# Ending the first attention bank by bank, and storing both projection halves before reading rows

## The chip, the cores and the metric

The kernel runs on the 8 cores of one Trainium2 chip. Two cores share one batch element and each runs the whole program for it up to the second attention; no core waits for another. The metric is the device time in microseconds (us) of the slowest core. Three runs of the kernel before gave 515.87, 495.91 and 498.15 us, with a median of 498.15; the profiled execution is a further one.

## The reference, cut to what matters

The whole is two layers of an early-fusion model on sequences of 709 tokens and 256 channels. The change lies in the first layer's differential attention: 32 query heads of 16 channels (eight groups of four that share one key and value head), a causal softmax, pairs of heads subtracted, and two projections by the same matrix with a transpose and a reshape between them.

```python
scores = jnp.einsum('bhqd,bhkd->bhqk', q, k) / math.sqrt(HD)
scores = jnp.where(causal, scores, -jnp.inf)
aw = jax.nn.softmax(scores, axis=-1)
aw = aw.reshape(Bx, NQ, 2, Sx, Sx)
aw = aw[:, :, 0] - lam * aw[:, :, 1]
attn = jnp.einsum('bhqk,bhkd->bhqd', aw, v) * (1.0 - LAMBDA_INIT)
attn = jnp.transpose(attn, (0, 2, 1, 3)).reshape(Bx, Sx, Hx)
y = attn @ Wproj
y = jnp.transpose(y, (0, 2, 1)).reshape(Bx, Sx, Hx)
return y @ Wproj
```

## The kernel before, in words

The program is a row of stages with a barrier between them: embedding, the q/k/v projection, the first attention (`stage_heads`), its output projection (`stage_proj`), a feed-forward layer, the second attention and a second feed-forward layer. Each engine runs its own written order of instructions, and semaphores tie the engines together. Here PE is the matmul engine, DVE and ACT read its results out of PSUM, POOL does masks and small additions, and SP issues the DMAs.

`stage_heads` goes through eight groups of four heads, one group in each `period(g)`. Within a period PE computes scores twice: into `psA`, three PSUM banks, from which DVE takes row maxima (`maxima`), and, with those maxima folded in, into `psB`, from which ACT writes exponentials `e` (`s_exp` counts them, 20 for a group). Keys lie across partitions and queries along columns in `e`. For causality POOL clears the upper triangle of the six diagonal blocks (`affine_select`, line 1056), each over the four heads at once, after all of the group's exponentials. One period later PE multiplies `e` by the values (`pv`, line 1288) in ten pieces: pieces 0 to 3 fill PSUM bank 0 of `psO` (512 queries), pieces 4 to 9 bank 1 (197 queries). The pieces 0, 1, 2, 3, 8 and 9 hold a diagonal block and wait for its mask.

What comes out has heads across partitions and must be turned. In the period after that DVE copies the two banks of `psO` to `oT` (`o_copy`, line 1173), PE turns them by transposes (`turn_o`, line 1248: four blocks of half 0, two of half 1) into `psM`, a single bank that the queries, keys and maxima use too, DVE divides by the softmax sums (`o_out`: reciprocal 1184, coefficient 1186, product 1190, into `w`), and POOL adds the pairs of heads into `att` (`add_pairs`, line 1042). So the loops run to `NG + 2` periods: 8 and 9 hold no scores, only the last groups' values, turns and outputs. Groups are numbered from 0; 6 and 7 are the last two.

`stage_proj` turns `att` (line 1450), multiplies by `Wproj` (line 1456), and gets `yT`, the output with channels across partitions, in two halves of 128 channels. SP stores each half to a scratch array in HBM (line 1384) and reads it back as rows of 256, which is the reference's reshape (line 1392): tiles 0 and 1 lie within the first half, tiles 2 to 5 need the second. Each tile is then turned (line 1467), copied by ACT (1441), multiplied by `Wproj` again (1475) and added to the residual by DVE (1425).

## Time and profile before

| What | Value |
|---|---|
| median of 3 runs (lowest to highest) | 498.15 us (495.91 to 515.87) |
| profiled execution: its own time / span of its slowest core (core 2) | 496.04 us / 494.3 us |
| busy share of the span: PE, DVE, ACT, POOL | 81%, 71%, 61%, 36% |
| core 2: masks of the last group begin | 243.25 us |
| core 2: last pair addition of the first attention begins | 253.27 us |
| core 2: first / second half of the projection's output stored from | 261.80 / 266.15 us |

Times count from the first instruction of a core. The shares are means over stages with very different limits, so a change at a stage's end is read from the instructions in order of time around it. There a row gives the start, the time from the first start to the last end of a run of like instructions, and in brackets how long the engine was idle before it and who released it. "SPq" is SP's DMA issue, and "PEld" PE's weight load. A float32 matmul of this kernel shows as two records, so a piece of four heads is eight.

### The profile page before, as it was taken

The numbers are of one execution on the slowest core, as the hardware profiler recorded it, in microseconds if no ns is written. First come the engines' busy times: TensorE is split into PE (matmuls) and PEld (weight loads), VectorE is DVE, ScalarE is ACT, GpSimd is POOL, SyncE is SP. The second block draws the span as 40 slices with busy tenths as digits, with TensorE's granted clock in tenths as the row PEclk, the third lists the DMA queues.
The fourth block names the chain that finished last, engine by engine and source line by source line (L and its number), as shares of the span: only waits on it lengthen the run. The fifth ranks groups of instructions, "written<-read, shape, count | busy, mean of one in ns | idle before, by whom it ended". The sixth has DMA issues, their size and how long they took to land. (4 is left out here: it accounts for less than half of the span.)

```text
span 494.3 us, 9424 instructions; the slowest of 8 cores (491.1 to 494.3 us)
## 1 busy us (share of the span) xinstructions
PE 398.5 (81%) x3280; PEld 256.9 (52%) x3283; DVE 350.4 (71%) x1161; ACT 301.0 (61%) x582; POOL 176.8 (36%) x311
## 2 busy tenths in 40 slices
PE   0797985979899898898866567479999999999244
PEld 0485653544554454544343424378777777775113
DVE  3678894898898988978342697676666566664695
ACT  1367771897887887978501568515556654575374
POOL 7100058634737539303340025143344333431000
PEclk9965895799999999999977789879999999999657
DMA  8891165547730000000003000020000000000000
GB/s 177 203 309 23 66 103 108 58 48 202 172 63 1 3 3 2 0 3 2 1 1 112 7 1 0 1 53 1 3 2 0 2 1 2 0 2 1 1 1 32
DMA packets 65969, 21.84 MB, mean 44 GB/s; under 512 B 53939, under 2 KB 63562, under 8 KB 65922
## 3 DMA queue, kind: packets, MB, share of 16 engines
q1 hardware_dynamic: 64650, 19.77, 18.3%
q10 hardware_dynamic: 1272, 1.48, 1.3%
q8 instruction: 26, 0.43, 0.4%
q14 instruction: 21, 0.17, 0.1%
HBM read 17.76 MB, written 3.48 MB: 43 GB/s over the span
## 5 line engine op out<-in xcount | busy, mean ns | idle before, releaser
L1100 ACT ACTIVATE heads_e<-heads_psB 128x512 f32<-128x512 f32 (+3 forms) x160 | 85.8, 559 | 24.7 <-PE heads_psB L1271 22.9
L2109 ACT ACTIVATE attn_e<-attn_masked_scores,attn_negm 128x709 f32<-128x709 f32 (+5 forms) x96 | 58.4, 610 | 47.8 <-DVE attn_negm L2156 47.6
L1271 PE MATMUL heads_psB<-heads_qT,heads_kT 98*128 98x197 bf16 (+2 forms) x320 | 56.9, 268 | 8.0 <-ACT heads_e L1100 7.9
L2156 DVE CUSTOM_DVE_ANT_0 attn_masked_scores<-attn_psS,attn_mask 128x709 f32<-128x709 f32 (+5 forms) x96 | 49.4, 560 | 19.4 <-PE attn_psS L2245 9.1
L1152 DVE CUSTOM_DVE_ANT_0 heads_masked<-heads_psA,raw_mask 128x454 bf16<-128x454 f32 (+3 forms) x128 | 50.8, 423 | 13.9 <-PE heads_psA L1260 13.7
L1260 PE MATMUL heads_psA<-heads_kT,heads_qT 96*128 96x454 bf16 (+6 forms) x256 | 56.6, 305 | 1.5 <-ACT heads_qT L1076 1.0
L1288 PE MATMUL heads_psO<-heads_e,heads_v 128*32 128x197 f32 (+5 forms) x640 | 50.1, 371 | 1.4 <-POOL heads_e L1056 1.4
L1147 DVE TENSOR_REDUCE heads_mpart<-heads_psA 128x1 f32<-128x512 f32 x64 | 41.4, 652 | 3.2 <-PE heads_psA L1260 3.1
L1056 POOL TENSOR_SCALAR_AFFINE_SELECT heads_e<-heads_e 128x512 f32<-128x512 f32 (+1 forms) x48 | 27.3, 607 | 40.0 <-ACT heads_e L1100 40.0
L1271 PEld LDWEIGHTS heads_psB<-heads_qT,heads_kT 98*128 98x128 bf16 x320 | 26.7, 99 | 26.9 <-ACT heads_qT L1080 10.5
L1260 PEld LDWEIGHTS heads_psA<-heads_kT,heads_qT 96*128 96x128 bf16 (+1 forms) x256 | 20.0, 103 | 29.7 <-DVE heads_mpart L1147 14.1
L1076 ACT ACTIVATE heads_qT<-heads_psM 96x768 bf16<-96x768 bf16 x32 | 25.6, 801 | 9.5 <-PE heads_psM L1235 9.5
L1080 ACT ACTIVATE heads_qT<-heads_psM 2x710 bf16<-2x710 bf16 x32 | 24.2, 755 | 2.8 <-PE heads_psM L1242 1.9
L1903 POOL TENSOR_TENSOR attn_q_rest<-raw_raw,attn_q_upper 128x710 fp32r<-128x710 f32 x7 | 11.8, 1691 | 39.0 <-DVE attn_q_upper L1898 39.0
L1152 DVE CUSTOM_DVE_ANT_0 heads_masked<-heads_psA,raw_mask,heads_mpart 128x128 bf16<-128x128 f32 x64 | 24.3, 380 | 0.0
L1288 PEld LDWEIGHTS heads_psO<-heads_e,heads_v 128*32 128x32 f32 x640 | 16.7, 108 | 13.4 <-issue 10.0
L2285 PE MATMUL attn_psP<-all_wv,raw_raw 128*128 128x128 f32 x192 | 23.5, 279 | 0.0
L2285 PEld LDWEIGHTS attn_psP<-all_wv,raw_raw 128*128 128x128 f32 x192 | 22.1, 192 | 2.5 <-ACT raw_raw L2117 2.2
L2249 PE MATMUL attn_psS<-raw_raw 64*128 64x454 f32 (+3 forms) x128 | 20.5, 414 | 1.9 <-DVE attn_negm L2156 1.9
L1042 POOL TENSOR_TENSOR all_att<-heads_w 128x128 f32<-128x128 f32 (+1 forms) x16 | 6.2, 387 | 42.6 <-DVE heads_w L1190 42.6
L2297 PE MATMUL attn_psO<-attn_e,attn_vp 128*64 128x355 f32 (+5 forms) x168 | 18.9, 344 | 0.0
L1235 PE MATMUL heads_psM<-all_ident,raw_stack 128*96 128x128 bf16 x192 | 17.3, 230 | 0.9 <-DVE heads_kT L1177 0.9
(387 smaller groups left out, 963.3 us busy)
## 6 DMA issues: line engine op xcount, KB each, us to landing
front_w<-in_L_ffn_w SPq DMA_DIRECT2D x2, 1024.0 KB, 17.1
q_scratch<-qkv_o SPq DMA_DIRECT2D x6, 256.0 KB, 2.1
raw_raw<-q_scratch SPq DMA_DIRECT2D x32, 48.0 KB, 3.6
front_w<-in_L_ffn_w_gate SPq DMA_DIRECT2D x1, 1024.0 KB, 17.9
front_w<-in_L_ffn_w_up SPq DMA_DIRECT2D x1, 1024.0 KB, 19.9
front_w<-in_L_ffn_w_down SPq DMA_DIRECT2D x1, 1024.0 KB, 17.2
all_wc<-in_L_attn_Wc SPq DMA_DIRECT2D x1, 1024.0 KB, 10.8
all_wq<-in_L_attn_Wq SPq DMA_DIRECT2D x2, 512.0 KB, 11.6
```

The costliest lines, as they stand in the source:

```text
L1056: pool.affine_select(out=block, in_=block, compare_op=ALU.is_ge, fill=0.0, base=0, pattern=[[0, QH], [1, min(P, cols)]], channel_multiplie ...
L1076: act.activation(qT[0:96, r, :], psQ[0:96, 0:TP], ACT.Copy).then_inc(s_qT, 1)
L1080: act.activation(qT[96:98, r, 0:T + 1], psMb[96:98, 0:T + 1], ACT.Copy).then_inc(s_mT, 1)
L1100: act.activation(e[:, s, r, B_AT[u]:B_AT[u] + B_COLS[u]], psB[:, (r + u) % 2, 0:B_COLS[u]], ACT.Exp, scale=HD ** -0.5).then_inc(s_exp, 1)
L1147: last = dve.tensor_reduce(far, scores, AX.X, ALU.max, negate=True)
L1152: last = dve.tensor_tensor_reduce(masked[0:rows, M_AT[i]:M_AT[i] + cols], scores, mask[0:rows, end - cols:end], -1.0, far if k0 else 3e38, ...
L1260: last = pe.matmul(psA[0:rows, bank, at:at + cols], qT[0:96, r, Q_AT[i]:Q_AT[i] + rows], kT[0:96, s, k0:k0 + cols], start=True, stop=True)
L1271: last = pe.matmul(psB[:, (r + u) % 2, at:at + cols], kT[:, s, j * P:(j + 1) * P], qT[:, r, q0:q0 + cols], start=True, stop=True)
L1288: last = pe.matmul(psO[32 * r:32 * r + 32, bank, c0:c0 + cols], v[:, s, j, :], e[:, s, r, at:at + cols], start=(j == 0), stop=final)
L2109: act.activation(e[0:rows, s, hh, E_AT[j]:E_AT[j] + w], masked[0:rows, u % 4, 0:w], ACT.Exp, bias=negm[0:rows, s, u:u + 1], scale=-1.0, ac ...
L2156: dve.tensor_tensor_reduce(masked[0:rows, u % 4, 0:w], psS[0:rows, b0:b0 + w], mask[0:rows, K_AT[j]:K_AT[j] + w], -1.0, 3e38, ALU.add, ALU ...
L2285: last = pe.matmul(psP[:, t * P:(t + 1) * P], xT[:, c, t * P:(t + 1) * P], w_pair(wv, c, m), start=(c == 0), stop=(c == DC - 1))
```

## The change

For the last two groups the turned outputs no longer share one bank. Group 6's half 1 goes to bank 0 of `psA`, group 7's halves to banks 1 and 2; only group 6's half 0 stays in `psM`. `s_pv` now counts twice a group, once for each bank of `psO`, and `o_copy` waits for each bank by itself. PE's loop ends with period 7; behind it both turns of group 6 are written ahead of group 7's values, and the turn of group 7's half 0 comes right behind piece 7. DVE's loop ends with period 8, and group 7's two halves follow as copy, output, copy, output. POOL masks the last group's heads 0 to 2 after their 15 exponentials and head 3 after the last five, under two semaphores, and PE waits for both. In the projection SP issues both stores and only then the six reads.

The first place is PE at the end of the first attention; `heads_psO` are the values, `heads_oT` the copies that are turned. Before:

```order
L1271 MATMUL heads_psB<-heads_qT,heads_kT 128x197
L1288 MATMUL heads_psO<-heads_e,heads_v 32x512 [waits heads_oT_ready,heads_diagonal_cut,heads_exps,heads_v_copied]
...
L1248 MATMUL heads_psM<-all_identf,heads_oT 128x128 [waits heads_oT_ready]
L1248 MATMUL heads_psM<-all_identf,heads_oT 128x128 x3
L1288 MATMUL heads_psO<-heads_e,heads_v 32x197 x12
L1248 MATMUL heads_psM<-all_identf,heads_oT 128x128 [waits heads_oT_ready,heads_o_read]
L1248 MATMUL heads_psM<-all_identf,heads_oT 128x128
L1288 MATMUL heads_psO<-heads_e,heads_v 32x197 x4
...
L1248 MATMUL heads_psM<-all_identf,heads_oT 128x128 [waits heads_oT_ready,heads_o_read]
L1248 MATMUL heads_psM<-all_identf,heads_oT 128x128 x3
L1248 MATMUL heads_psM<-all_identf,heads_oT 128x128 [waits heads_oT_ready,heads_o_read]
```

And PE at the same place now:

```order
L1264 MATMUL heads_psM<-all_identf,heads_oT 128x128 [waits heads_o_read,heads_maxed,heads_oT_ready,heads_mT_ready,heads_qT_ready]
L1264 MATMUL heads_psM<-all_identf,heads_oT 128x128 x3
L1264 MATMUL heads_psA<-all_identf,heads_oT 128x128 [waits heads_oT_ready]
L1264 MATMUL heads_psA<-all_identf,heads_oT 128x128
L1306 MATMUL heads_psO<-heads_e,heads_v 32x512 [waits heads_diagonal_cut_first_heads,heads_oT_ready,heads_diagonal_cut,heads_exps,heads_v_copied]
...
L1306 MATMUL heads_psO<-heads_e,heads_v 32x197 x16
L1264 MATMUL heads_psA<-all_identf,heads_oT 128x128 [waits heads_oT_ready]
L1264 MATMUL heads_psA<-all_identf,heads_oT 128x128 x3
...
L1264 MATMUL heads_psA<-all_identf,heads_oT 128x128 [waits heads_oT_ready]
L1264 MATMUL heads_psA<-all_identf,heads_oT 128x128
```

Group 6's two turns moved from between the value pieces to ahead of them, group 7's first turn moved from behind all pieces to behind the eighth (the 16 matmuls of pieces 4 to 7), and the waits for `o_read`, DVE's last reading of `psM`, are gone from all turns but the first.

The second place is SP in the projection. Before:

```order
L1384 DMA y_scratch<-proj_yT 128x709 [waits proj_yT_ready0]
L1392 DMA proj_z<-y_scratch 128x256 [waits proj_y_stored0]
L1392 DMA proj_z<-y_scratch 128x256
L1384 DMA y_scratch<-proj_yT 128x709 [waits proj_yT_ready1]
L1392 DMA proj_z<-y_scratch 128x256 [waits proj_y_stored1]
L1392 DMA proj_z<-y_scratch 128x256 x2
```

SP at the same place now:

```order
L1416 DMA y_scratch<-proj_yT 128x709 [waits proj_yT_ready0]
L1416 DMA y_scratch<-proj_yT 128x709 [waits proj_yT_ready1]
L1426 DMA proj_z<-y_scratch 128x256 [waits proj_y_stored0]
L1426 DMA proj_z<-y_scratch 128x256
L1426 DMA proj_z<-y_scratch 128x256 [waits proj_y_stored1]
L1426 DMA proj_z<-y_scratch 128x256 x2
```

The second store moved past the wait for the first store's landing and past the first two reads.

The third place is POOL's masks of the last group, now (before, six instructions of four heads stood there behind one wait):

```order
L1046 TENSOR_TENSOR all_att<-heads_w 128x2x32 [waits heads_o_read]
L1060 AFFINE_SELECT heads_e<-heads_e 128x3x128 [waits heads_exps]
L1060 AFFINE_SELECT heads_e<-heads_e 128x3x128 x4
L1060 AFFINE_SELECT heads_e<-heads_e 128x3x69
L1060 AFFINE_SELECT heads_e<-heads_e 128x128 [waits heads_exps]
L1060 AFFINE_SELECT heads_e<-heads_e 128x128 x4
L1060 AFFINE_SELECT heads_e<-heads_e 128x69
```

Six instructions became twelve, and the first six moved ahead of the wait for the last head's exponentials.

```diff
--- before.py
+++ after.py
@@ -786,6 +786,8 @@
 PIECES_AT = [0, 0, 4, 7, 10]
 PV_STEP = 1
 M_STEP = 3
+
+TURN_BEHIND = 7
 
 
 MASK_AT = BANK_COLS - P
@@ -1008,13 +1010,15 @@
         psM = k.ps(ctx, "psM", [P, 512], F32)
         psQ = psMb = psM[:, :].bitcast(BF16)
 
+        turned = lambda g, half: {(NG - 2, 1): psA[:, 0, :], (NG - 1, 0): psA[:, 1, :], (NG - 1, 1): psA[:, 2, :]}.get((g, half), psM)
+
         s_lt, s_le, s_coef = sem("lam_step"), sem("lam_exp"), sem("coef_ready")
         s_init, s_initv = sem("constants_pool"), sem("constants_dve")
         s_vc = sem("v_copied")
         s_K, s_kT, s_Q, s_qT, s_M, s_mT = sem("k_turned"), sem("kT_ready"), sem("q_turned"), sem("qT_ready"), sem("m_turned"), sem("mT_ready")
         s_A, s_max, s_mh, s_mS = sem("scoresA"), sem("maxed"), sem("m_high"), sem("mS_ready")
         s_B, s_exp, s_pv, s_oT, s_oturn, s_on = sem("scoresB"), sem("exps"), sem("pv"), sem("oT_ready"), sem("o_turned"), sem("o_read")
-        s_sel = sem("diagonal_cut")
+        s_sel, s_sel3 = sem("diagonal_cut"), sem("diagonal_cut_first_heads")
         s_rc1, s_rc2, s_att = sem("recip"), sem("coefs"), sem("att_written")
 
         with nc.Block() as block:
@@ -1049,16 +1053,26 @@
                     s = g % 2
                     if 1 <= g <= NG:
 
-                        pool.wait_ge(s_exp, 20 * g)
-                        for piece in DIAGONAL:
-                            _, _, cols, at = PIECES[piece]
-                            block = e[:, 1 - s, :, at:at + min(P, cols)]
-                            pool.affine_select(out=block, in_=block, compare_op=ALU.is_ge, fill=0.0, base=0,
-                                               pattern=[[0, QH], [1, min(P, cols)]], channel_multiplier=-1).then_inc(s_sel, 1)
+                        def cut(r0, r1, signal):
+                            for piece in DIAGONAL:
+                                _, _, cols, at = PIECES[piece]
+                                block = e[:, 1 - s, r0:r1, at:at + min(P, cols)]
+                                pool.affine_select(out=block, in_=block, compare_op=ALU.is_ge, fill=0.0, base=0,
+                                                   pattern=[[0, r1 - r0], [1, min(P, cols)]], channel_multiplier=-1).then_inc(signal, 1)
+
+                        if g < NG:
+                            pool.wait_ge(s_exp, 20 * g)
+                            cut(0, QH, s_sel)
+                        else:
+
+                            pool.wait_ge(s_exp, 20 * g - 5)
+                            cut(0, QH - 1, s_sel3)
+                            pool.wait_ge(s_exp, 20 * g)
+                            cut(QH - 1, QH, s_sel)
                     if g < NG:
                         pool.wait_ge(front.s_raw[g], 96)
                         if g >= 2:
-                            pool.wait_ge(s_pv, g - 1)
+                            pool.wait_ge(s_pv, 2 * g - 2)
                         pool.tensor_tensor(v[:, s, :, 0:HD], raw[:, g, :, 5, :], zero[:, :].unsqueeze(2).to_broadcast([P, NT, HD]), ALU.add).then_inc(s_vc, 1)
                     if g + 2 < NG:
                         pool.wait_ge(s_Q, 4 * g + 4)
@@ -1088,7 +1102,7 @@
                 def period(g):
                     s = g % 2
                     if g >= 2:
-                        act.wait_ge(s_pv, g - 1)
+                        act.wait_ge(s_pv, 2 * g - 2)
                     for r in range(QH):
                         n = 4 * g + r
                         if n == 3:
@@ -1167,8 +1181,7 @@
 
                 def o_copy(g, half):
 
-                    if half == 0:
-                        dve.wait_ge(s_pv, g + 1)
+                    dve.wait_ge(s_pv, 2 * g + half + 1)
                     c0, c1 = ((0, 512), (512, T))[half]
                     dve.tensor_copy(oT[:, c0:c1], psO[:, half, 0:c1 - c0]).then_inc(s_oT, 1)
 
@@ -1179,7 +1192,7 @@
                 def o_out(g, s, half):
 
                     for c0, c1 in (((0, 4), (4, 6))[half],):
-                        o = psM[:, 0:(c1 - c0) * P].rearrange("p (c r d) -> p c r d", r=QH, d=32)
+                        o = turned(g, half)[:, 0:(c1 - c0) * P].rearrange("p (c r d) -> p c r d", r=QH, d=32)
                         dve.wait_ge(s_oturn, 2 * g + half + 1)
                         dve.reciprocal(rc[:, 0, c0:c1, :], o[:, :, :, 16]).then_inc(s_rc1, 1)
                         dve.wait_ge(s_rc1, 2 * g + half + 1)
@@ -1219,8 +1232,11 @@
                         if n == 4:
                             lambda_factors()
 
-                for g in range(NG + 2):
+                for g in range(NG + 1):
                     period(g)
+                for half in range(2):
+                    o_copy(NG - 1, half)
+                    o_out(NG - 1, (NG - 1) % 2, half)
 
             @block.tensor
             def _(pe):
@@ -1245,7 +1261,7 @@
                 def turn_o(g, half):
                     c0, c1 = ((0, 4), (4, 6))[half]
                     for c in range(c0, c1):
-                        last = pe.transpose(psM[:, (c - c0) * P:(c - c0 + 1) * P], oT[:, c * P:(c + 1) * P], k.identf[:, :])
+                        last = pe.transpose(turned(g, half)[:, (c - c0) * P:(c - c0 + 1) * P], oT[:, c * P:(c + 1) * P], k.identf[:, :])
                     last.then_inc(s_oturn, 1)
 
                 def a_tile(n, r, s, u):
@@ -1281,13 +1297,15 @@
                         if g >= 1:
                             pe.wait_ge(s_oT, 2 * g)
                     if q0 == j * P:
+                        if g == NG - 1:
+                            pe.wait_ge(s_sel3, DIAGONAL.index(piece) + 1)
                         pe.wait_ge(s_sel, NT * g + DIAGONAL.index(piece) + 1)
                     bank, c0 = q0 // 512, q0 % 512
                     final = piece == len(PIECES) - 1 or PIECES[piece + 1][1] // 512 != bank
                     for r in range(QH):
                         last = pe.matmul(psO[32 * r:32 * r + 32, bank, c0:c0 + cols], v[:, s, j, :], e[:, s, r, at:at + cols],
                                          start=(j == 0), stop=final)
-                    if piece == len(PIECES) - 1:
+                    if final:
                         last.then_inc(s_pv, 1)
 
                 turn_k(0, 0)
@@ -1342,8 +1360,23 @@
                             pe.wait_ge(s_oT, 2 * (g - 2) + r)
                             turn_o(g - 2, r - 1)
 
-                for g in range(NG + 2):
+                for g in range(NG):
                     period(g)
+
+                pe.wait_ge(s_qT, 4 * NG)
+                pe.wait_ge(s_mT, 4 * NG)
+                pe.wait_ge(s_max, 4 * NG * AU)
+                pe.wait_ge(s_on, 2 * (NG - 3) + 2)
+                for half in range(2):
+                    pe.wait_ge(s_oT, 2 * (NG - 2) + half + 1)
+                    turn_o(NG - 2, half)
+                for piece in range(len(PIECES)):
+                    pv(NG - 1, (NG - 1) % 2, piece)
+                    if piece == TURN_BEHIND:
+                        pe.wait_ge(s_oT, 2 * NG - 1)
+                        turn_o(NG - 1, 0)
+                pe.wait_ge(s_oT, 2 * NG)
+                turn_o(NG - 1, 1)
 
 
 Y_PIECES = ((0, 512), (512, T))
@@ -1379,9 +1412,10 @@
             def _(sp):
                 flat = k.ys[0:T, :].rearrange("t n -> (t n)").rearrange("(c p t) -> p c t", c=DC, p=P)
                 for c in range(DC):
-
                     sp.wait_ge(s_yT[c], len(Y_PIECES))
                     sp.dma_start(flat[:, c, :], yT[:, c, :]).then_inc(s_st[c], 16)
+                for c in range(DC):
+
                     sp.wait_ge(s_st[c], 16)
                     for t in range(TILES):
                         if (t >= Z_EARLY) != (c > 0):
```

## Rows read from the trace of the kernel before

**Rows 1.** The view of all cores: span and mean granted TensorE clock.
```profile
core 2: 494.3 us, clock 0.900
```

**Rows 2.** Instructions in order of time, core 2, first attention's end: start, us, engine, line, operation.
```profile
240.31 0.32 POOL L1042 TENSOR_TENSOR all_att<-heads_w 128x64 f32<-128x64 f32 x1 [3.06 <-DVE heads_w L1190]
...
241.96 0.96 DVE L1173 COPY heads_oT<-heads_psO 128x512 f32<-128x512 f32 x2 [1.73 <-PE heads_psO L1288]
...
243.25 3.41 POOL L1056 TENSOR_SCALAR_AFFINE_SELECT heads_e<-heads_e 128x512 f32<-128x512 f32 x6 [2.63 <-ACT heads_e L1100]
...
244.04 2.36 PE L1288 MATMUL heads_psO<-heads_e,heads_v 128*32 128x512 f32 x32 [1.43 <-POOL heads_e L1056]
...
246.93 1.21 PE L1288 MATMUL heads_psO<-heads_e,heads_v 128*32 128x197 f32 x24
...
248.07 0.44 PE L1248 MATMUL heads_psM<-all_identf,heads_oT 128*128 128x128 f32 x2
...
248.44 1.00 PE L1288 MATMUL heads_psO<-heads_e,heads_v 128*32 128x197 f32 x24
...
249.50 0.96 DVE L1173 COPY heads_oT<-heads_psO 128x512 f32<-128x512 f32 x2 [0.22 <-PE heads_psO L1288]
...
250.34 0.63 PE L1248 MATMUL heads_psM<-all_identf,heads_oT 128*128 128x128 f32 x4 [0.91 <-DVE heads_oT L1173]
...
251.50 0.42 DVE L1190 TENSOR_TENSOR heads_w<-heads_psM,heads_rc 128x256 f32<-128x256 f32 x1
...
251.98 0.44 PE L1248 MATMUL heads_psM<-all_identf,heads_oT 128*128 128x128 f32 x2 [1.02 <-DVE heads_w L1190]
...
253.27 0.32 POOL L1042 TENSOR_TENSOR all_att<-heads_w 128x64 f32<-128x64 f32 x1 [0.81 <-DVE heads_w L1190]
```

**Rows 3.** Groups by line and form, core 2, same stretch: busy us, mean ns | idle before.
```profile
L1056 POOL TENSOR_SCALAR_AFFINE_SELECT heads_e<-heads_e 128x512 f32<-128x512 f32 x5 | 3.0, 637 | 2.6 <-ACT heads_e L1100 2.6
...
L1056 POOL TENSOR_SCALAR_AFFINE_SELECT heads_e<-heads_e 128x276 f32<-128x276 f32 x1 | 0.5, 463 | 0.0
...
L1173 DVE COPY heads_oT<-heads_psO 128x197 f32<-128x197 f32 x1 | 0.4, 353 | 0.0
```

**Rows 4.** Instructions in order of time, core 2, the projection stage.
```profile
261.80 0.34 SPq L1384 DMA_DIRECT2D y_scratch<-proj_yT  x1
...
263.82 0.34 ACT L1438 ACTIVATE proj_yT<-proj_psY 128x197 f32<-128x197 f32 x1 [2.05 <-PE proj_psY L1456]
...
265.29 0.82 SPq L1392 DMA_DIRECT2D proj_z<-y_scratch  x2
...
266.15 0.43 SPq L1384 DMA_DIRECT2D y_scratch<-proj_yT  x1
...
268.73 2.08 PE L1475 MATMUL proj_psY<-all_wp,proj_zT 128*128 128x256 f32 x4
...
269.08 1.62 SPq L1392 DMA_DIRECT2D proj_z<-y_scratch  x4
...
271.14 0.69 PE L1467 MATMUL proj_psT<-all_identf,proj_z 128*128 128x128 f32 x2 [0.34 <-DMA proj_z<-y_scratch]
...
271.62 1.91 PE L1475 MATMUL proj_psY<-all_wp,proj_zT 128*128 128x256 f32 x4
```

**Rows 5.** Table by stretch, core 2: PE, PEld, DVE, ACT, POOL busy, PEclk, DMA share, GB/s.
```profile
254.90:260.20 5.30, 5.28 (x16) 3.68 (x17) 1.23 (x2) 0.81 (x1) 4.32 (x9) 0.50 0.01 2
...
262.00:264.00 2.00, 1.78 (x7) 0.90 (x5) 0.81 (x3) 0.18 (x1) 0.00 (x0) 1.00 0.47 182
```

**Rows 6.** Instructions in order of time, core 1, the projection stage.
```profile
256.75 0.34 SPq L1384 DMA_DIRECT2D y_scratch<-proj_yT  x1
...
259.14 0.81 SPq L1392 DMA_DIRECT2D proj_z<-y_scratch  x2
...
265.76 0.69 PE L1467 MATMUL proj_psT<-all_identf,proj_z 128*128 128x128 f32 x2 [1.41 <-DMA proj_z<-y_scratch]
```

**Rows 7.** Instructions in order of time, core 0, the projection stage.
```profile
269.97 1.03 PE L1475 MATMUL proj_psY<-all_wp,proj_zT 128*128 128x256 f32 x4
```


## The prediction

> **What bounds the kernel now.** I read the view of all cores first: core 2 is the slowest, with a span of 494.3 us [rows 1], so times below are core 2's unless another is named. No engine is full over the whole span, so I went straight to the instructions in order of time where the change lies. At the first attention's end [rows 2] the reader is to see a chain that goes through four engines one after the other. POOL masks the last group from 243.25, right when ACT's last exponential releases it. PE multiplies by the values from 244.04 to 249.44, one stream of which two pieces are turns of group 6. Only then does DVE copy (249.50), PE turn (250.34), DVE divide (its product ends 251.50 + 0.42 = 251.92), PE turn again (251.98) and POOL add (253.27). The second turn waited 1.02 us for DVE's product, because both halves go through one PSUM bank. So this end is bound by latency, not by an engine, and everything behind it waits at a barrier. In the projection [rows 4] SP is the thing to watch: the second half is ready at 263.82 + 0.34 = 264.16, but its store is issued at 266.15, since SP waits for the first store (261.80 to 265.29) and issues two reads. PE then waits only 0.34 us for the third tile, because the first two keep it busy with a slow clock: 2.08 us for a product that takes 1.03 where the clock is full [rows 4, 7].
>
> **The change, step by step.**
>
> Masks. POOL is busy with a pair addition until 240.31 + 0.32 = 240.63 [rows 2], then it can cut three heads. One cut of 512 elements takes 637 ns and one of 276 takes 463 [rows 3], a line of 0.74 ns for an element over 260 ns. By it 384 elements take 0.54, 207 take 0.41 and 128 take 0.35. The six cuts before took 3.41 with 5 x 0.637 + 0.463 = 3.65 of durations, so they overlap by 0.05 each. The three-head cuts come to about 5 x 0.54 + 0.41 - 0.25 = 2.9 and end at 243.5. That is 0.3 behind the last exponential, so POOL is late next: the first one-head cut ends at 243.5 + 0.35 = 243.9. Before, the first four-head cut ended at 243.25 + 0.64 = 243.89. I take **0.0**. If three heads cost as much as four (3.41), the values start 0.5 later; if the cost were all by the element (2.56), 0.45 earlier. Behind the first piece POOL was no limit and is none: PE's stream of 2.36 us shows idle time only ahead of it.
>
> Group 6's turns. The copies of group 6 end at 241.96 + 0.96 = 242.92, and PE has nothing to do from there to 244.04. The two turns take 0.63 + 0.44 = 1.07 [rows 2], so they fit into what was idle. The stream of values loses 246.40 to 246.93 and 248.07 to 248.44, together 0.9. If that cover is gone (a late copy), they cost up to these 0.9 again. POOL's additions for group 6 now come behind twelve cuts instead of six, while PE is in the values; nobody waits for them but the barrier.
>
> Group 7. Bank 0 is full at 244.04 + 2.36 = 246.40, and DVE's copy of it runs beside pieces 4 to 7. Six pieces of bank 1 take 1.21 + 1.00 = 2.21 [rows 2], four 1.47, so the first turn starts at 246.40 + 1.47 = 247.87. From a first turn's start to the end of DVE's product are 251.92 - 250.34 = 1.58: 249.45. Then DVE copies bank 1, 0.35 [rows 3], and PE begins 0.15 later (before: 249.50 + 0.69 of the large copy to 250.34): 249.95. The last values are long done by then: 247.87 + 0.6 for the turn + 0.74 for two pieces = 249.2. From the second turn's start to POOL's last addition are 253.27 - 251.98 = 1.29: 251.24. Against 253.27 that is **-2.0**, with bounds of -1.5 and -2.5 by the masks.
>
> Clock at the projection's start. There PE runs 5.30 us at a granted clock of 0.50 [rows 5], after a stretch from 249.44 in which it did 1.07 of work. Now it rests about 1.8 us less ahead of the same work. The ends are 0 (it falls as before) and -2.65 (no half clock at all). The rest stays mostly idle, which is nearest to the first; I take **-0.4**.
>
> Stores. The second store is issued at 264.16 instead of 266.15. It took 269.08 - 266.15 = 2.9 to be seen, the first 3.5 [rows 4], so the reads go out at 267.1 to 267.7 instead of 269.08 and the third tile lands, 2.06 behind, at 269.2 to 269.8. PE is not free before 268.73 + 2.08 = 270.81. So of two microseconds only the 0.34 that PE waited are gained, **-0.34**; on core 1 the same wait is 1.41 [rows 6]. What comes next is PE at half clock. Core 0 had its full clock back for the second product (1.03 against 1.91 [rows 7, 4]). If core 2's comes back as early, the second product gains 0.9 and two turns about 0.25 each; the ends are 0 and -1.4, and I take **-0.3**, nearer to core 2's own rows.
>
> Here a row and a rule of the Trainium skill differ in what they would make of this step. The first store's bytes move between 262 and 264, at 182 GB/s [rows 5], while SP saw it done only at 265.29; bytes of a second store issued at 264.16 would be over by about 266.4, and reads issued at 265.29 would barely meet them. The page "DMA: Bandwidth & Descriptors" of the Trainium skill, section "Queues, rings and completion order", says that on each DMA engine descriptors are consumed in ring order, which speaks against putting a large store ahead of the reads. By it the first tiles would come later wherever the two are issued close together. That is the first rival.
>
> Extra semaphore counts and waits cost nothing I can see: PE's new waits stand before work that starts later anyhow.
>
> Sum: 0.0 - 2.0 - 0.4 - 0.34 - 0.3 = **-3.0**. Against the profiled execution's 496.04 that is 493.0; against the median, 2.1 higher, 495.1. I take a base of 496.6, a quarter of the way from the one to the other, since the lowest run, 495.91, lies beside the profiled one, and forecast **493.6**. The rivals go from the same base.
>
> **Rivals.**
>
> *The reads queue behind the second store, and the projection gains nothing.* On core 1 the first store is seen after 259.14 - 256.75 = 2.39 [rows 6]; the second half is ready 264.16 - 261.80 = 2.36 behind the first store's issue [rows 4]. There SP issues the store (0.43) just ahead of the reads, and its bytes (up to 1.3) go first. The first tile comes up to 1.7 late, which eats the 1.41 and the clock's gain. For: core 1's rows. Against: core 2's 3.5 leaves room. Only the -2.0 stays: **494.6**, and 494.0 to 496.2 by the two bases.
>
> *The clock comes back early at both places* (core 0's row at the second, half of the 2.65 at the first): -2.0 - 1.3 - 0.34 - 1.4 = -5.0: **491.6**.
>
> *Slower.* The same 1.7 fall on the slowest core, PE rests longer, and the clock stays at half for all six products of rows. Four that I hold to be at full speed then take 1.91 instead of 1.03, +3.5. With -2.0 + 1.7 + 3.5 the time is 3.2 above, **499.8**. It decides where the second half is ready no later than the first store is seen. Against: PE works without a gap once tiles are there, and on core 0 it had the clock back within one product.
>
> *It does not do what it says*: the first turn behind piece 7 waits for a late copy, or the three-head cuts run no earlier than the rest. Then values, turn and division follow each other as before: **496.6**.
>
> **Numbers.** Chances: forecast 0.55, reads behind the store 0.2, early clock 0.12, slower 0.06, no effect 0.07. The range has to hold the forecast by either base with its bounds (from 496.04 - 5.0 = 491.0 to 498.15 - 1.5 = 496.7), the first rival and the fourth: **491.0 to 497.5**. A change of 2% (10 us) is about what a measurement of this kernel can tell from none; no case here reaches it, so faster 0.03, within 0.95, slower 0.02.
>
> **What would show it.** Right: group 6's turns stand before the values; the values' stream is one piece of some 5 us with one turn inside; POOL's last addition begins about 8.0 us behind the last exponential instead of 10.0 (243.25 to 253.27); the second store is issued within 0.1 of the second half being ready; PE shows no wait ahead of the third tile. Wrong: the first values start more than 0.3 later after the last exponential than now (masks), reads that land more than 2.5 behind their issue (ring order), or a granted clock of 0.5 for more of the projection than before.

## The result, and the profile after

The changed kernel took 503.34 us, the median of 11 runs (492.48 to 533.11); the kernel before, run with it, 506.43 (11 runs, 495.91 to 529.29). In most runs of either kernel some of the cores had a lower granted clock and took some per cent longer, which lifts both medians; the ratio is taken over the other runs and is **0.9892 [0.985, 0.9934]**. So the change gains about 1%, less than the 2% that count as faster. The median of 503.34 lies 6 us above the top of my range, 497.5, while the three runs that the ratio uses, 492.48, 493.94 and 494.21, lie around the forecast of 493.6, in part by luck (see the part on the median below).

The profiled execution of the changed kernel took 500.67 us. The view of its cores (span, mean granted TensorE clock) says which of them can be read:

```profile
core 0: 498.7 us, clock 0.870
core 1: 499.0 us, clock 0.863
core 2: 490.0 us, clock 0.901
...
core 4: 490.6 us, clock 0.903
```

Cores 0 and 1 had the lower clock. What follows is read on cores 2 to 7; core 2 answers to [rows 1], 494.3 us at 0.900.

The first attention's end on core 2, in order of time (start, us, engine, line, operation, idle before and its releaser):

```profile
237.14 0.32 POOL L1046 TENSOR_TENSOR all_att<-heads_w 128x64 f32<-128x64 f32 x1 [3.06 <-DVE heads_w L1203]
...
237.41 4.24 POOL L1060 TENSOR_SCALAR_AFFINE_SELECT heads_e<-heads_e 128x384 f32<-128x384 f32 x12
...
238.51 1.51 ACT L1114 ACTIVATE heads_e<-heads_psB 128x453 f32<-128x453 f32 x3 [0.17 <-PE heads_psB L1287]
...
239.32 0.63 PE L1264 MATMUL heads_psM<-all_identf,heads_oT 128*128 128x128 f32 x4
...
239.78 0.38 PE L1264 MATMUL heads_psA<-all_identf,heads_oT 128*128 128x128 f32 x2
...
240.57 3.70 PE L1306 MATMUL heads_psO<-heads_e,heads_v 128*32 128x512 f32 x64 [0.41 <-POOL heads_e L1060]
...
243.00 0.69 DVE L1186 COPY heads_oT<-heads_psO 128x512 f32<-128x512 f32 x1 [1.44 <-PE heads_psO L1306]
...
244.20 0.66 PE L1264 MATMUL heads_psA<-all_identf,heads_oT 128*128 128x128 f32 x4
...
244.79 0.66 PE L1306 MATMUL heads_psO<-heads_e,heads_v 128*32 128x197 f32 x16
...
245.40 0.42 DVE L1203 TENSOR_TENSOR heads_w<-heads_psA,heads_rc 128x256 f32<-128x256 f32 x1
245.74 0.35 DVE L1186 COPY heads_oT<-heads_psO 128x197 f32<-128x197 f32 x1
...
246.15 0.44 PE L1264 MATMUL heads_psA<-all_identf,heads_oT 128*128 128x128 f32 x2 [0.70 <-DVE heads_oT L1186]
...
247.44 0.32 POOL L1046 TENSOR_TENSOR all_att<-heads_w 128x64 f32<-128x64 f32 x1 [1.08 <-DVE heads_w L1203]
```

Of the kernel before, core 2, two rows of the same view are needed beside those ahead of the prediction, ACT's last exponentials and the first tile's turn in the projection:

```profile
241.67 1.51 ACT L1100 ACTIVATE heads_e<-heads_psB 128x453 f32<-128x453 f32 x3 [0.17 <-PE heads_psB L1271]
...
267.60 1.09 PE L1467 MATMUL proj_psT<-all_identf,proj_z 128*128 128x128 f32 x4 [3.81 <-DMA proj_z<-y_scratch]
```

ACT's last exponential ends at 238.51 + 1.51 = 240.02 now and ended at 241.67 + 1.51 = 243.18 before; every time of this stage is counted from there. POOL's twelve cuts now begin 2.6 us ahead of it, in one stretch with nothing between three heads and the fourth. Group 6's turns stand ahead of the values, in PE's idle time. The values begin 240.57 - 240.02 = 0.55 behind the last exponential (before 244.04 - 243.18 = 0.86 [rows 2]) and are one stream with one turn in it. POOL's last addition begins 7.42 behind it (before 10.09).

The projection on core 2:

```profile
255.06 2.72 SPq L1416 DMA_DIRECT2D y_scratch<-proj_yT  x2
...
257.08 0.34 ACT L1472 ACTIVATE proj_yT<-proj_psY 128x197 f32<-128x197 f32 x1 [2.05 <-PE proj_psY L1490]
...
258.20 5.29 SPq L1426 DMA_DIRECT2D proj_z<-y_scratch  x6
...
262.17 1.09 PE L1501 MATMUL proj_psT<-all_identf,proj_z 128*128 128x128 f32 x4 [5.12 <-DMA proj_z<-y_scratch]
...
263.30 2.07 PE L1509 MATMUL proj_psY<-all_wp,proj_zT 128*128 128x256 f32 x4
...
265.17 0.63 PE L1501 MATMUL proj_psT<-all_identf,proj_z 128*128 128x128 f32 x2
...
265.60 1.47 PE L1509 MATMUL proj_psY<-all_wp,proj_zT 128*128 128x256 f32 x4
```

Against [rows 4], the third tile's turn (265.17) waits for nothing any more. But the wait ahead of the first tile has grown from 3.81 to 5.12: it is turned 262.17 - 255.06 = 7.11 behind the first store's issue, where it was 267.60 - 261.80 = 5.80.

Single cores differ by more than the effects, so I took the same segments on every core of a profile but those with the lower clock. Means in us; the first segment runs from the last exponential's end to the projection's first transpose:

| Profile (cores) | heads' end | to first store | first store to first tile | first to third tile | third tile to last residual sum | rest of program |
|---|---|---|---|---|---|---|
| before (8) | 11.98 | 6.64 | 5.17 | 4.06 | 7.49 | 217.1 |
| after (6) | 9.08 | 6.50 | 6.60 | 3.02 | 7.10 | 216.4 |
| after again, e3 (8) | 9.08 | 6.70 | 5.82 | 3.00 | 7.32 | 218.3 |

Before, the heads' end took 11.75 on six cores, 11.98 on core 6 and 13.38 on core 0. I compare with 11.75.

### The profile page after: what moved, and what is told of

It reads as the page before. It is cut to its first block and busy times, and to the rows that moved or that the text cites. A ratio compares the mean times of both kernels' runs of the same rounds, so it can differ in the third digit from the quotient of the medians.

```text
span 499.0 us, 9437 instructions; the slowest of 8 cores (487.5 to 499.0 us)
## 1 busy us (share of the span) xinstructions
PE 412.0 (83%) x3283; PEld 261.7 (52%) x3283; DVE 348.6 (70%) x1161; ACT 300.3 (60%) x582; POOL 177.9 (36%) x317
## 5 line engine op out<-in xcount | busy, mean ns | idle before, releaser
L1287 PE MATMUL heads_psB<-heads_qT,heads_kT 98*128 98x197 bf16 (+2 forms) x320 | 62.0, 289 | 4.0 <-ACT heads_e L1114 3.9
L1276 PE MATMUL heads_psA<-heads_kT,heads_qT 96*128 96x454 bf16 (+6 forms) x256 | 61.8, 329 | 1.2 <-ACT heads_qT L1090 1.0
L1306 PE MATMUL heads_psO<-heads_e,heads_v 128*32 128x197 f32 (+5 forms) x640 | 55.0, 401 | 0.4 <-POOL heads_e L1060 0.4
L1060 POOL TENSOR_SCALAR_AFFINE_SELECT heads_e<-heads_e 128x512 f32<-128x512 f32 (+5 forms) x54 | 28.1, 560 | 41.3 <-ACT heads_e L1114 41.3
L1287 PEld LDWEIGHTS heads_psB<-heads_qT,heads_kT 98*128 98x128 bf16 x320 | 28.7, 104 | 25.7 <-ACT heads_qT L1094 9.0
L1276 PEld LDWEIGHTS heads_psA<-heads_kT,heads_qT 96*128 96x128 bf16 (+1 forms) x256 | 21.2, 107 | 33.3 <-DVE heads_negm L1166 12.6
L1251 PE MATMUL heads_psM<-all_ident,raw_stack 128*96 128x128 bf16 x192 | 19.0, 246 | 1.1 <-DVE heads_kT L1190 1.1
```

The lines of the kernel that those rows point to most:

```text
L1060: pool.affine_select(out=block, in_=block, compare_op=ALU.is_ge, fill=0.0, base=0, pattern=[[0, r1 - r0], [1, min(P, cols)]], channel_mult ...
L1276: last = pe.matmul(psA[0:rows, bank, at:at + cols], qT[0:96, r, Q_AT[i]:Q_AT[i] + rows], kT[0:96, s, k0:k0 + cols], start=True, stop=True)
L1287: last = pe.matmul(psB[:, (r + u) % 2, at:at + cols], kT[:, s, j * P:(j + 1) * P], qT[:, r, q0:q0 + cols], start=True, stop=True)
L1306: last = pe.matmul(psO[32 * r:32 * r + 32, bank, c0:c0 + cols], v[:, s, j, :], e[:, s, r, at:at + cols], start=(j == 0), stop=final)
```

## The experiments

*Theories.* **A**: the heads' end gives 2 to 3 us and the projection next to nothing, since its third-tile wait is traded for a later first tile. **B**: the measured 1.1% is more than A allows, so the order of the stores gives the rest.

**Each part alone, and the whole again.** The changed kernel with SP's old order (e1):

```diff
                 for c in range(DC):
                     sp.wait_ge(s_yT[c], len(Y_PIECES))
                     sp.dma_start(flat[:, c, :], yT[:, c, :]).then_inc(s_st[c], 16)
-                for c in range(DC):
                     sp.wait_ge(s_st[c], 16)
```

> The new end of the first attention alone; the projection keeps its old order of store, reads, store, reads. Theory A (the heads' end gives all, the new store order nothing, because the first reads come later): from the last exponential's end to the projection's first transpose 9.1 us on every core (before 11.75), the first tile turned 4.5 to 5.8 us behind the first store's issue as before, and the time 2.7 us below before, ratio 0.9945, no slower than the whole change. Theory B (the store order gives the rest of the measured 1.1%): the same 9.1, ratio 0.9945, and the whole change beats it by 2 us or more.

Measured: ratio 0.995 [0.9913, 0.9988], median 497.07. Heads' end 9.08, first tile 4.93 behind the first store, third 4.13 behind the first: the projection is that of before.

The kernel before with the opposite edit in its projection (e2):

```diff
+                for c in range(DC):
+
                     sp.wait_ge(s_st[c], 16)
```

> The new store order alone; the first attention's end as before. Theory A: the first tile turned 6 to 7 us behind the first store's issue (before 4.5 to 5.8), no wait ahead of the third tile, the projection from its first transpose to its last residual addition as long as before (mean of undisturbed cores 23.3 us, plus or minus 0.5), ratio 1.000 within 0.003. Theory B: the projection 1 us shorter or more, ratio 0.996 or lower.

Measured: 509.63 (494.38 to 512.19, 8 runs), beside 508.35 of before; from these runs comes no ratio. On six cores of its profile the heads' end is 11.75, the first tile comes 5.70 behind the first store and the third 3.00 behind the first. The whole stage takes 22.74 there, from its first transpose to its last residual sum, 0.6 less than the 23.35 of before: between the two theories, and the first tile is less late than A had it (6 to 7).

The changed kernel, as it is, once more (e3):

> The changed kernel once more, beside its two parts. Theory A: by its undisturbed cores (last exponential to projection 9.08 against 11.75, projection 23.2 against 23.35) it is 2.8 us faster, ratio 0.9943; the 0.989 measured first is then too large, since its interval reached to 0.9934. Theory B: 0.989 again.

Measured: 0.9959 [0.9917, 1.000], median 497.43. Its segments are in the table. With the part at 0.995 and the whole at 0.9959, **B is not borne out**: the old order of the stores lost nothing that these ratios show, though their intervals, 0.4% to either side, leave room for a difference of some tenths of a per cent. This ratio and the first one have 0.9917 to 0.9934 in common.

**Is it SP's order that makes the first tile late?** The second store goes to ACT's queue, so that SP issues the first reads right when the first store is seen (e4):

```diff
-                for c in range(DC):
-                    sp.wait_ge(s_yT[c], len(Y_PIECES))
-                    sp.dma_start(flat[:, c, :], yT[:, c, :]).then_inc(s_st[c], 16)
+                sp.wait_ge(s_yT[0], len(Y_PIECES))
+                sp.dma_start(flat[:, 0, :], yT[:, 0, :]).then_inc(s_st[0], 16)
...
+                act.wait_ge(s_yT[1], len(Y_PIECES))
+                act.dma_start(flat[:, 1, :], yT[:, 1, :]).then_inc(s_st[1], 16)
```

> The change with the second store issued by ACT on its own queue as soon as the half is ready; SP issues the first store, waits for it, and reads. If the first reads are late because SP stands behind the second store, or because they share a ring with it: first tile 4.5 to 5.8 us behind the first store's issue, third tile without a wait, projection about 1 us shorter than in the changed kernel. If it is the second store's bytes in memory or in the DMA engines, whoever issues them: first tile still 6 to 7 us behind the first store.

Measured: 0.9959 [0.9913, 1.0004], median 505.52. The first tile still comes 5.81 behind the first store, as with one queue (5.82). Core 2:

```profile
256.67 0.35 SPq L1415 DMA_DIRECT2D y_scratch<-proj_yT  x1
...
259.05 0.37 ACTq L1474 DMA_DIRECT2D y_scratch<-proj_yT  x1
...
259.58 4.51 SPq L1425 DMA_DIRECT2D proj_z<-y_scratch  x6
...
262.79 1.09 PE L1503 MATMUL proj_psT<-all_identf,proj_z 128*128 128x128 f32 x4 [4.13 <-DMA proj_z<-y_scratch]
```

The reads go out 259.58 - 256.67 = 2.91 behind the first store (2.53 in the mean of the cores) and the tile is turned 262.79 - 259.58 = 3.21 later (mean 3.28). Before, it took 267.60 - 265.29 = 2.31 from the one to the other (mean 2.30). The 5.81 lies between what the two expectations set (up to 5.8, and 6 to 7); what decides is that one queue gives the same. So neither SP's place nor a shared queue is the cause. A store that was issued just ahead of the reads is enough, on whichever queue.

**Does the amount of stored bytes set the delay?** A third store of the same size stands behind the second on SP, into a scratch array that nobody reads at that point, so 354.5 KB more are under way when the reads are issued (e9):

```diff
+                spare = k.ks[0:T, :].rearrange("t n -> (t n)").rearrange("(p t) -> p t", p=P)
+                sp.dma_start(spare, yT[:, 1, :]).then_inc(s_spare, 16)
```

> The changed kernel with a third store of the same 354.5 KB (the second half once more, to a scratch array that nobody reads) on SP behind the second. If bytes of a store in front of or beside the reads make the first tile late: it comes about 1 us later still, 6.7 to 7.5 us behind the first store's issue (changed kernel 5.4 to 6.5, old order 4.5 to 5.6). If it is SP's issue time alone: 0.43 later, 6.2. If the time of the first store's landing sets it: 5.8 as it is.

Measured: one run, 499.88 beside 495.76 of before. The first tile comes 9.24 behind the first store (7.98 to 10.13), 3.4 later than in e3, where I had expected about 1. The stretches of core 2 in this kernel (us; PE, PEld, DVE, ACT and POOL busy; PEclk; DMA share; GB/s) show why; its reads are issued from 265.58 on:

```profile
263.83:265.50 1.67, 0.00 (x0) 0.00 (x0) 1.11 (x7) 0.34 (x1) 0.00 (x0) 1.00 0.27 102
265.50:267.50 2.00, 0.00 (x0) 0.00 (x0) 0.00 (x0) 0.00 (x0) 0.00 (x0) 0.99 1.15 199
267.50:269.50 2.00, 0.00 (x0) 0.00 (x0) 0.00 (x0) 0.00 (x0) 0.00 (x0) 0.50 0.98 165
269.50:272.00 2.50, 0.09 (x1) 0.12 (x2) 0.00 (x0) 0.00 (x0) 0.00 (x0) 0.50 0.75 178
```

The trace keeps every packet with its size, 2,836 bytes for a store and 1,024 for a read, and so tells them apart. In the mean of the cores the third store's packets took 275 ns each, against 116 for the first store's, so that it lasted 2.5 us instead of 1.1, and the reads' packets begin only when it is nearly over, 2.48 behind their issue.

And the stretches behind the reads' issue (us) in the changed kernel, core 2 of the first profile; then core 6 of e3, the same kernel again; then core 6 of e1, with the old order:

```profile
258.20:259.20 1.00, 0.00 (x0) 0.00 (x0) 0.04 (x1) 0.00 (x0) 0.00 (x0) 1.00 1.05 357
259.20:260.20 1.00, 0.00 (x0) 0.00 (x0) 0.00 (x0) 0.00 (x0) 0.00 (x0) 0.73 0.64 70
260.20:261.20 1.00, 0.00 (x0) 0.00 (x0) 0.00 (x0) 0.00 (x0) 0.00 (x0) 0.50 0.86 159
261.20:262.20 1.00, 0.03 (x1) 0.06 (x1) 0.00 (x0) 0.00 (x0) 0.00 (x0) 0.50 0.13 39
```

```profile
255.60:256.60 1.00, 0.00 (x0) 0.00 (x0) 0.37 (x3) 0.00 (x0) 0.00 (x0) 1.00 0.56 213
256.60:257.60 1.00, 0.00 (x0) 0.00 (x0) 0.00 (x0) 0.00 (x0) 0.00 (x0) 1.00 0.98 270
257.60:258.60 1.00, 0.35 (x2) 0.29 (x2) 0.00 (x0) 0.00 (x0) 0.00 (x0) 0.63 0.44 142
```

```profile
257.86:258.86 1.00, 0.00 (x0) 0.00 (x0) 0.68 (x5) 0.00 (x0) 0.00 (x0) 1.00 0.02 5
258.86:259.86 1.00, 0.00 (x0) 0.00 (x0) 0.00 (x0) 0.00 (x0) 0.00 (x0) 1.00 0.84 248
259.86:260.86 1.00, 0.59 (x3) 0.38 (x4) 0.00 (x0) 0.29 (x1) 0.00 (x0) 0.87 0.94 370
```

All three carry the same bytes, one store and two reads: 357 + 70 + 159 + 39 = 625 KB, 213 + 270 + 142 = 625 and 5 + 248 + 370 = 623. The packets show their order. Counted from the reads' issue, in the mean of eight cores, the store's packets run from 0.42 to 1.78 in e3 and the reads' from 1.59 to 2.79; in e1 the reads' run from 0.98 to 2.41 and the store's from 1.91 to 3.30. From the first of these packets to the end of the last it is 2.37 us in e3 and 2.33 in e1. So in e3 the whole takes no longer with the store first; the reads come behind the store's bytes instead of ahead of them. In the first profile something else is added: on cores 2 to 7 the reads' packets begin at 1.20, only 0.2 later than in e1, but run to 3.09, which is 1.9 us where e1 has 1.4 and e3 1.2, and on core 2 the DMA engines are 0.64 and 0.86 busy in the second and third microsecond at only 70 and 159 GB/s. What slowed the packets there, and the third store's in e9, is not shown.

**The masks.** The last group's masks whole again, four heads behind all 20 exponentials, with the rest of the change (e5; PE's wait for the first three heads goes with it):

```diff
-                        if g < NG:
-                            pool.wait_ge(s_exp, 20 * g)
-                            cut(0, QH, s_sel)
-                        else:
-
-                            pool.wait_ge(s_exp, 20 * g - 5)
-                            cut(0, QH - 1, s_sel3)
-                            pool.wait_ge(s_exp, 20 * g)
-                            cut(QH - 1, QH, s_sel)
+                        pool.wait_ge(s_exp, 20 * g)
+                        cut(0, QH, s_sel)
```

> The changed kernel with the last group's masks whole again: six cuts of four heads behind all twenty exponentials. Theory A (the masks are worth the 0.30 us by which the first values start earlier, 0.56 instead of 0.86 behind the last exponential): first values at 0.86, last exponential to projection 9.08 + 0.30 = 9.4 us. Rival (the values' stream needs the small cuts too, being followed more closely now): the values also stretch, and it is 9.6 or more.

Measured: one run, 492.12 beside 495.76. Heads' end 9.38 to 9.40 on the cores, values 0.86 behind the last exponential. So the split masks give 0.31. Core 2, then the cuts of the changed kernel by form (busy us, mean ns | idle):

```profile
243.38 3.41 POOL L1060 TENSOR_SCALAR_AFFINE_SELECT heads_e<-heads_e 128x512 f32<-128x512 f32 x6 [2.63 <-ACT heads_e L1107]
...
244.17 3.70 PE L1297 MATMUL heads_psO<-heads_e,heads_v 128*32 128x512 f32 x64 [0.71 <-POOL heads_e L1060]
```

```profile
L1060 POOL TENSOR_SCALAR_AFFINE_SELECT heads_e<-heads_e 128x384 f32<-128x384 f32 x5 | 2.4, 523 | 0.0
L1060 POOL TENSOR_SCALAR_AFFINE_SELECT heads_e<-heads_e 128x128 f32<-128x128 f32 x5 | 1.3, 293 | 0.0
...
L1060 POOL TENSOR_SCALAR_AFFINE_SELECT heads_e<-heads_e 128x207 f32<-128x207 f32 x1 | 0.4, 397 | 0.0
```

**The banks.** The new order, but every turn in `psM` again, each behind DVE's reading of the one before (e10):

```diff
-        turned = lambda g, half: {(NG - 2, 1): psA[:, 0, :], (NG - 1, 0): psA[:, 1, :], (NG - 1, 1): psA[:, 2, :]}.get((g, half), psM)
+        turned = lambda g, half: psM
...
                     pe.wait_ge(s_oT, 2 * (NG - 2) + half + 1)
+                    pe.wait_ge(s_on, 2 * (NG - 2) + half)
                     turn_o(NG - 2, half)
```

and the like ahead of group 7's turns.

> The changed order with all turns in the one old bank, so each turn waits until DVE has read the one before. If order alone gives the gain: 9.1 us from the last exponential to the projection. If the separate banks matter: the second turn of group 6 now waits for DVE's product (0.9 us behind the first turn's landing) and holds up the values, which start 0.5 to 1.0 later; 9.6 to 10.1 us.

Measured: one run, 492.51 beside 495.76. Heads' end 10.17, so the banks give 10.17 - 9.08 = 1.09. They give it at a place that I had not priced, group 6 (core 2):

```profile
238.96 0.63 PE L1264 MATMUL heads_psM<-all_identf,heads_oT 128*128 128x128 f32 x4
...
240.85 0.41 PE L1264 MATMUL heads_psM<-all_identf,heads_oT 128*128 128x128 f32 x2 [1.26 <-DVE heads_w L1203]
...
241.19 3.70 PE L1306 MATMUL heads_psO<-heads_e,heads_v 128*32 128x512 f32 x64
...
246.76 0.44 PE L1264 MATMUL heads_psM<-all_identf,heads_oT 128*128 128x128 f32 x2 [0.70 <-DVE heads_oT L1186]
```

Group 6's second turn waits 1.26 for DVE and holds up the values, which begin 1.64 behind the last exponential instead of 0.55. Group 7's last turn waits for its copy by 0.70, with one bank and with three: there the banks give nothing.

**One piece earlier.** DVE's copy of bank 0 ends at 243.69 in the changed kernel and the turn starts at 244.20, because piece 7 still runs. The turn behind piece 6 (e6):

```diff
-TURN_BEHIND = 7
+TURN_BEHIND = 6
```

> The changed kernel with the first turn of group 7 behind piece 6 instead of piece 7. If the chain turn, division, small copy, turn sets the end: one piece less ahead of it, 0.33 us, so last exponential to projection 8.75 us. If bank 0's copy (0.69 us and some 0.15 to be seen, beside three pieces of 0.33) comes too late: 8.9 to 9.1. If the last pieces then hold up the small copy: 9.08 as it is.

Measured: one run, 491.09 beside 495.76; heads' end 8.87 (0.21 less). Then timed, together with the two kernels below:

> The changed kernel with the first turn of group 7 behind piece 6, timed. From the traces so far: last exponential to projection 8.87 against 11.75 (-2.9), projection 0.4 shorter than before on average. Theory A: 3.3 us faster, ratio 0.9933, between the two ratios measured for the change (0.989 and 0.996). Theory B (the change's true gain is the first 1.1%): 0.988.

Measured: **0.9917 [0.9888, 0.9946]**, median 493.81 (491.38 to 497.14, 12 runs) beside 498.25 of before. Heads' end 8.87. On core 2 the turn starts 3.86 behind the last exponential, 0.32 earlier than with piece 7, but the last values now end at 243.31 and the copy of bank 1 begins at 243.37, 1.65 behind the turn's start instead of 1.54: from here on the last pieces hold up that copy.

**Other orders of the stores on top of it.** First SP's old order (e12, the edit of e1):

> The same end of the first attention with the old order of stores and reads. Theory A: last exponential to projection 8.87, first tile 4.5 to 5.6 us behind the first store, third tile 3.5 to 5.2 behind the first, projection 23.3 on average; 2.9 us faster than before, ratio 0.994. The difference to the new order, 0.4, is below what the timing tells.

Measured: 0.9936 [0.9902, 0.997], median 494.61; first tile 4.97 behind the first store, third 3.84 behind the first. Then (e13) reads 0 and 1 ahead of the second store, which goes out in two halves of 64 partitions, reads 2 and 3 behind the first half and 4 and 5 behind the second:

```diff
+                sp.dma_start(flat[0:64, 1, :], yT[0:64, 1, :]).then_inc(s_st[1], 16)
+                sp.dma_start(flat[64:P, 1, :], yT[64:P, 1, :]).then_inc(s_last, 16)
+                sp.wait_ge(s_st[1], 16)
+                read((2, 3))
```

> The same end of the first attention; SP reads tiles 0 and 1 ahead of the second store, and issues that store as two of 64 partitions, so that tiles 2 and 3 wait only for the first of them. If the bytes of a store beside the reads are the cost of the new order: first tile 4.5 to 5.6 behind the first store as in the old order, third tile 3.0 to 3.7 behind the first tile, projection 22.3 to 22.8; ratio 0.992. If a landing costs the same for half the bytes: third tile at 3.5 to 4.5 as in the old order, and no gain over it.

Measured: 0.993 [0.9899, 0.9961], median 494.98; 5.05 and 3.69. The intervals of all three lie over each other. From the first store to the third tile's turn they take 9.23 (e6), 8.81 (e12) and 8.74 (e13), so no order of the stores is shown to beat another by more than some tenths.

## Why the prediction was right or wrong, point by point

**The median: wrong, and the step that failed is the base.** "I take a base of 496.6, a quarter of the way from the one to the other" assumed that the next runs would lie where two of the first three had; the third, 515.87, was on record and got no weight in the base or in the range. Run beside the changed kernel, the kernel before measured 506.43, 9.8 above that base, and with 29 runs each it later gave 508.35 and 498.25. The range of 491.0 to 497.5 had no room for a base that moves by 10 us. That three runs lie around 493.6 is in part luck: the five lowest of those 11 runs of before (495.91 to 500.37) have 498.15 in their middle, 1.6 above my base, and by the first ratio the gain is 5.4 where I had 3.0, so two errors largely cancel. The sum of -3.0 is judged by the segments below, not by that median.

**Masks: mis-sized.** "I take 0.0" because POOL's three-head cuts were to end at 243.5, 0.3 late. The line I drew gave 0.54 us for 384 elements and 0.35 for 128; they take 523 and 293 ns. Six three-head cuts from 237.41 on come to 5 x 0.523 + 0.397 less the overlaps of 0.05 each, some 2.7 where I had 2.9, and are done about 0.1 behind the last exponential; the first single cut then takes 0.29 instead of 0.35. It is -0.31 (e5), within the bounds of ±0.5.

**Group 6's turns: right.** They lie in PE's idle time, 239.32 to 240.16, and the values' stream lost both pieces. What I had not priced is that this cover needs the second bank: with one, the second turn waits for DVE, the values begin 1.09 later and 1.09 of the gain is gone (e10).

**Group 7: right in mechanism, a little small.** I had -2.0, with bounds of -1.5 and -2.5. The addition begins 10.09 - 7.42 = 2.67 earlier, or 2.36 without the masks. Piece by piece: the first turn at 247.87 would be 4.69 behind the last exponential (243.18), measured 244.20 - 240.02 = 4.18; of these 0.51 the masks are 0.31, and the rest is that the turn starts 244.20 - 240.57 - 2.36 = 1.27 behind the full bank where I took 1.47. From there to the addition I had 251.24 - 247.87 = 3.37, measured 247.44 - 244.20 = 3.24. The last turn no longer waits for DVE's reading of a bank, and what remains ahead of it is DVE's copy, 0.70, as the sum had it (copy, then 0.15, then the turn). DVE still writes the product ahead of that copy (245.40, then 245.74), as its order says; no run put the copy first.

**Of the 2.67** the runs show 0.31 for the masks and 1.09 for the banks, each taken out alone from the whole. If the parts simply add up, the other 1.27 are the order itself, turns ahead of and inside the values; no run removed it alone.

**Clock at the projection's start: -0.4 predicted, and some -0.4 in the mean of many cores.** The two profiles of the table don't show it: the stretch from the first transpose to the first store takes 6.64 before, 6.50 and 6.70 after. But no edit touches this stretch itself, and every run but e2 has the new heads' end, or most of it, ahead of it. Over 86 cores with the new end it takes 6.28 in the mean, over 14 with the old one (before and e2) 6.70; the cores left out of the table and the like two of e2 are left out here too. The granted clock in it is 0.61 to 0.70 on those 14 cores. With the new end it is above that on 55 of the 86, and on nine it stays at 1.00, the full 2.4 GHz, and the stretch takes 4.8. Core 2 of before, then core 0 in the single run of e6 (the whole stretch each, columns as above):

```profile
254.92:261.80 6.88, 6.88 (x22) 4.79 (x23) 1.92 (x3) 1.15 (x2) 4.29 (x9) 0.62 0.00 1
```

```profile
248.39:253.19 4.80, 4.55 (x22) 3.09 (x23) 1.92 (x3) 1.15 (x2) 4.29 (x9) 1.00 0.00 2
```

So the term has its size only as a mean: a single core gains up to 1.9 us or nothing.

**Stores: the wait is gone, its worth was mis-sized, and the first rival had the mechanism.** I took -0.34 from core 2; from the first to the third tile the mean over the cores fell by 4.06 - 3.02 = 1.04, to which core 1's 1.41 [rows 6] is nearer. In return the first tile came 0.65 (e3) to 1.43 (the first profile) later, which the forecast had at nothing. The wrong step was "bytes of a second store issued at 264.16 would be over by about 266.4, and reads issued at 265.29 would barely meet them". Its first half held: in e3 the store's packets are over 0.39 + 1.78 = 2.17 behind its issue, where I had 2.24. Its second half took core 2's 3.5 for the first store to be seen, the longest of the eight cores, whose mean is 2.87, and so had the reads issued 1.13 behind the second store. In e3 they go out 0.39 behind it, and the store's bytes stand ahead of theirs; in the first profile it is 0.86, and slower packets add to it. The first tile was turned 3.0 to 3.4 behind the reads' issue in the means, against 2.30 before, past the 2.5 that I had set as the sign against me. The rival set 1.7 for it and a gain of nothing; the stage as a whole, from its first transpose to its last residual sum, went from 23.35 to 23.22 and 22.85. The rival's time, 494.6, cannot be told from mine by any of these runs.

The rival rested on the order of descriptors in a ring, and in e3 the packets do come in that order, the store's first. e4 shows that one ring is not needed: with the second store in ACT's queue the first tile is as late (5.81 against 5.82). On three of its cores (1, 4 and 6) the reads' packets even begin first, 0.9 to 1.1 behind their issue, and still end at 3.1 to 3.5, with the store's in between. Here another section of the Trainium skill's page "DMA: Bandwidth & Descriptors" bears on it, "Issuing engines are not separate DMA queues": DMAs of different issuers run on the same 16 engines and interleave. That is what e4's packets show.

**Clock at the projection's end: -0.3 predicted, -0.39 and -0.17 measured** (7.49 to 7.10 and 7.32). In the changed kernel core 2's second product took 1.47, in the middle between the 1.91 of before [rows 4] and core 0's 1.03 [rows 7]: the clock came back within that product.

**The total.** By the segments the two stages gain 2.67 + 0.13 = 2.8 us in the first profile and 2.67 + 0.50 = 3.2 in the second: the predicted -3.0 in its size, with other terms. Measured is 1 - 0.9892 (5.4 us of 498) and 1 - 0.9959 (2.0). Why the two differ isn't shown. What is: the time of everything behind the projection, which no edit touches, lay between 215.8 and 220.7 us on the cores of these profiles (without the two of the first profile and the two of e2 that are left out above), and the time is that of the slowest of eight such cores. Some tenths in one stage can't be read from a ratio here, and I don't claim them.

## What to carry to other kernels

At the end of a stage that several engines finish in turn, count the chain from the last event that no edit moves (here the last exponential): in the changed kernel it repeated to 0.03 us from core to core, while whole runs differ by 2 us and more. A second PSUM bank was worth a bank's turnaround (1.09 us) where PE has other work behind the turn, and nothing where the turn waits for its own copy. Moving a store ahead of reads costs the reads part of the store's time, whichever queue it goes through, so price the first reads and the last ones together, and take the time of a landing from all cores: the slowest core had the longest. A base for a forecast needs more than three runs when one of the three lies 18 us above the others.

The best version measured is the changed kernel with `TURN_BEHIND = 6`: 0.9917 [0.9888, 0.9946]. It can't be told from the changed kernel by its time, only by its heads' end, 8.87 against 9.08.

## What the runs showed of the hardware that I had not expected

A read that is issued just behind a store of 354.5 KB gets its bytes behind the store's: the first two reads' packets ran from 1.59 to 2.79 us behind their issue (e3), against 0.98 to 2.41 with the store issued behind them (e1), while store and reads together took 2.37 and 2.33. With the store on another queue the first tile was as late (e4, 5.81 against 5.82 behind the first store). In the first profile of the same kernel the reads' packets took 1.9 us from first to last instead of e3's 1.2, on core 2 with the DMA engines 0.64 and 0.86 busy at 70 and 159 GB/s: busy DMA engines were no sign there that bytes moved at the rate seen elsewhere.

POOL's mask costs less by the piece than a line through two sizes said: 637 and 463 ns for 512 and 276 elements [rows 3] gave 0.54 and 0.35 us for 384 and 128, and they took 523 and 293 ns. Splitting a mask by heads is cheap here: 4.24 us for twelve cuts against 3.41 for six.
